# Weight loads in halves and on two issuers, the last low parts on VectorE, the last output in two banks, instruction orders redrawn

### What is the reference?

```python
x = x + tanh(g_xattn[0]) * wkv(layernorm(x), ctx)      # softmax-like recurrence over the tokens
h = fwht(layernorm(x) * SU_ug) / 64                    # Walsh-Hadamard transform, 256
h = silu(h @ W_gate.T * (Wscale_g * 64)) * (h @ W_up.T * (Wscale_u * 64))      # 1024 wide
x = x + tanh(g_ffn[0]) * (fwht(h * SU_dp) / 64) @ W_down.T * (Wscale_dp * 64)
q = layernorm(x) / sqrt(256)
x = x + tanh(g_xattn[1]) * softmax(where(mask, q @ ctx.T, -1e30)) @ ctx        # 0 where all is masked
f = layernorm(x); p = softmax(f @ Wg.T); e = argmax(p)                         # 8 experts of rank 64
x = x + tanh(g_ffn[1]) * B[e] @ (A[e] @ f) * 4 * p[e]
```

### What does the change do?

Loads: SyncE issues x of group 0, then gate and up in halves of 512 columns, each half with a semaphore of its own; ScalarE issues the Hadamard matrix, the identity, the vectors and group 0's context. The rest of x and context is cut into group 1 and the others. End: the low parts of groups 6 and 7 are made by VectorE; the last group's second sequence goes to a bank of its own (`output_last`), and its two sequences are combined and stored one by one. The orders of all five engines are drawn anew, in the loop too. The helpers `last_butterfly` and `weight_pair` are defined and not called; the tile `pair` holds the expert weights' fp16 parts.

```diff
+        def output_bank(g, b):
+            return (up_p[0], gate_p[0])[isinstance(g, int) and g == GROUPS - 1 and b]
...
             sp.dma_start(x_all[:, 0:GW], x_tok[:, 0:GW]).then_inc(x0_in, 16)
-            sp.dma_start(vec[:, :], vecs).then_inc(vec_in, 16)
-            sp.dma_start(ident[:, :], ident_in).then_inc(ident_arrived, 16)
-            sp.dma_start(v_all[:, 0:GW], ctx_chan[:, 0:GW]).then_inc(v0_in, 16)
-            sp.dma_start(had[:, :], hadamard).then_inc(had_in, 16)
-            sp.dma_start(raw_gate[:, :, :], w_gate_t).then_inc(gate_in, 16)
-            sp.dma_start(raw_up[:, :, :], w_up_t).then_inc(up_in, 16)
+            for c in range(2):
+                sp.dma_start(raw_gate[:, :, c * 512:(c + 1) * 512], w_gate_t[:, :, c * 512:(c + 1) * 512])\
+                    .then_inc(gate_in[c], 16)
+            for c in range(2):
+                sp.dma_start(raw_up[:, :, c * 512:(c + 1) * 512], w_up_t[:, :, c * 512:(c + 1) * 512])\
+                    .then_inc(up_in[c], 16)
             sp.dma_start(raw_down[:, :, :], w_down_t).then_inc(down_in, 16)
-            sp.dma_start(x_all[:, GW:], x_tok[:, GW:]).then_inc(rest_in, 16)
-            sp.dma_start(v_all[:, GW:], ctx_chan[:, GW:]).then_inc(rest_in, 16)
+            sp.dma_start(x_all[:, GW:2 * GW], x_tok[:, GW:2 * GW]).then_inc(next_in, 16)
+            sp.dma_start(v_all[:, GW:2 * GW], ctx_chan[:, GW:2 * GW]).then_inc(next_in, 16)
+            sp.dma_start(x_all[:, 2 * GW:], x_tok[:, 2 * GW:]).then_inc(rest_in, 16)
+            sp.dma_start(v_all[:, 2 * GW:], ctx_chan[:, 2 * GW:]).then_inc(rest_in, 16)
...
-            with sp.Fori(0, GROUPS) as g:
+            with sp.Fori(0, GROUPS - 1) as g:
                 store(g)
-            sp.wait_ge(stored, 16 * GROUPS)
+            for b in range(GB):
+                sp.wait_ge(S["out_dve"], after("out_dve", f"x4_{b}", GROUPS - 1))
+                sp.dma_start(out_tok[:, ((GROUPS - 1) * GB + b) * D:((GROUPS - 1) * GB + b + 1) * D],
+                             x_all[:, ((GROUPS - 1) * GB + b) * D:((GROUPS - 1) * GB + b + 1) * D])\
+                    .then_inc(stored, 16)
+            sp.wait_ge(stored, 16 * (GROUPS + GB - 1))
...
-            mask_low(6, 1)
-            mask_low(6, 0)
             root4(7)
-            mask_low(7, 0)
-            mask_low(7, 1)
...
+            act.dma_start(had[:, :], hadamard).then_inc(had_in, 16)
+            act.dma_start(ident[:, :], ident_in).then_inc(ident_arrived, 16)
+            act.dma_start(vec[:, :], vecs).then_inc(vec_in, 16)
+            act.dma_start(v_all[:, 0:GW], ctx_chan[:, 0:GW]).then_inc(v0_in, 16)
...
-            def weight_squares(w, k):
+            def weight_squares(w, c):
                 raw, arrived, done = ((raw_up, up_in, up_squared), (raw_gate, gate_in, gate_squared))[w]
-                if k == 0:
-                    act.wait_ge(arrived, 16)
-                squares(squared[:, w, k * INTER:(k + 1) * INTER], raw[:, k, :], done)
+                act.wait_ge(arrived[c], 16)
+                squares(squared[:, w, c, :, :], raw[:, :, c * 512:(c + 1) * 512], done)
...
+                if p >= 2:
+                    dve.wait_ge(S["ffn_dve"], after("ffn_dve", f"h{p - 2}", g))
...
+            def combine_last(g, b):
+                dve.wait_ge(S["moe_dve"], after("moe_dve", "coef", g))
+                dve.wait_ge(S["out_pe"], after("out_pe", f"y{b}", g))
+                nc.vector.scalar_tensor_tensor(xg(g, b), output_bank(g, b)[:, b * D:(b + 1) * D],
+                                               mcoef[:, b:b + 1], xg(g, b), ALU.mult, ALU.add)\
+                    .then_inc(S["out_dve"], 1)
...
+            def masked_low(g, j):
+                dve.wait_ge(S["moe_act"], after("moe_act", f"mhi{j}", g))
+                nc.vector.tensor_tensor(hm_h[1][:, 2 * j:2 * j + 2, :], hm_f[:, 2 * j:2 * j + 2, :],
+                                        hm_h[0][:, 2 * j:2 * j + 2, :], ALU.subtract)\
+                    .then_inc(S["moe_dve"], 1)
...
+            combine(5)
             shift4(7)
+            masked_low(6, 1)
+            masked_low(6, 0)
+            choice_factor(6)
             n4_low(7)
             largest_logit(7)
             pick(7)
             combine(6)
-            choice_factor(7)
             masked(7, 0)
             masked(7, 1)
-            combine(7)
+            masked_low(7, 0)
+            choice_factor(7)
+            masked_low(7, 1)
+            combine_last(7, 0)
+            combine_last(7, 1)
...
                     pe.wait_ge(ident_arrived, 16)
+                if isinstance(g, int) and g > 0:
+                    pe.wait_ge(S["ffn_dve"], after("ffn_dve", "lo", g - 1))
...
+                    pe.wait_ge(squares, c + 1)
                     for k in range(KH):
-                        pe.wait_ge(squares, k + 1)
-                        o = nc.tensor.matmul((down_p, mix_p)[c][:, :], ones_b[:, :],
-                                             squared[:, w, k * INTER + c * 512:k * INTER + (c + 1) * 512],
+                        o = nc.tensor.matmul((down_p, mix_p)[c][:, :], ones_b[:, :], squared[:, w, c, k, :],
...
                 if n == 0:
                     pe.wait_ge(had_in, 16)
-                    pe.wait_ge(gate_in, 16)
-                if n == 2:
-                    pe.wait_ge(up_in, 16)
+                pe.wait_ge((up_in, gate_in)[w][c], 16)
...
-                if a == j == 0 and not late(g):
+                if a == j == 0 and late(g):
+                    pe.wait_ge(S["ffn_dve"], after("ffn_dve", "h2", GROUPS - 1))
+                    pe.wait_ge(S["out_dve"], after("out_dve", "x4_1", g - 1))
+                elif a == j == 0:
 
                     pe.wait_ge(S["ffn_dve"], after("ffn_dve", "h2", g + 2))
                 if a == 0:
                     pe.wait_ge(S["moe_act"], after("moe_act", f"mhi{j}", g))
+                elif late(g):
+                    pe.wait_ge(S["moe_dve"], after("moe_dve", f"mlo{j}", g))
                 else:
                     pe.wait_ge(S["moe_pool"], after("moe_pool", f"mlo{j}", g))
                 for m in (2 * j, 2 * j + 1):
-                    output_product(g, 0, a, m)
+                    o = output_product(g, 0, a, m)
+                if isinstance(g, int) and g == GROUPS - 1 and a == j == 1:
+                    o.then_inc(S["out_pe"], 1)
 
...
-                pe.wait_ge(S["moe_pool"], after_all("moe_pool", MASK_LOW, g))
+                if late(g):
+                    pe.wait_ge(S["moe_dve"], after_all("moe_dve", MASK_LOW, g))
+                else:
+                    pe.wait_ge(S["moe_pool"], after_all("moe_pool", MASK_LOW, g))
                 for a, m in B_STEPS:
                     o = output_product(g, 1, a, m)
                 o.then_inc(S["out_pe"], 1)
 
+            def output_last(g, a, j):
+
+                if a == j == 0:
+                    pe.wait_ge(S["moe_act"], after("moe_act", "hc0", g))
+                if a == 0:
+                    pe.wait_ge(S["moe_act"], after("moe_act", f"mhi{j}", g))
+                else:
+                    pe.wait_ge(S["moe_dve"], after("moe_dve", f"mlo{j}", g))
+                for m in (2 * j, 2 * j + 1):
+                    o = output_product(g, 1, a, m)
+                if a == j == 1:
+                    o.then_inc(S["out_pe"], 1)
+
             n1_transposed(0)
             prep(0)
-            column_sums(1)
             prep(1)
             prep(2)
+            prep(3)
+            column_sums(1)
+            prep(4)
             y_transposed(0)
-            prep(3)
             column_sums(0)
-            prep(4)
-            n2_transposed(0)
             down_cross()
             prep(5)
+            n2_transposed(0)
+            prep(6)
             gate(0, 0)
             gate(0, 1)
-            prep(6)
-            up(0, 0)
             up(0, 1)
             n1_transposed(1)
+            up(0, 0)
             prep(7)
             gate(0, 2)
-            gate(0, 3)
             transform_down(0)
             transform_down(1)
+            up(0, 2)
+            gate(0, 3)
             transform_down(2)
+            transform_down(3)
             up(0, 3)
-            transform_down(3)
-            up(0, 2)
+            down_first(0, 0, 0)
+            down_first(0, 0, 1)
             y_transposed(1)
-            down_first(0, 0, 0)
-            moe_cross_sums()
-            down_first(0, 0, 1)
             down_first(0, 0, 2)
             down_first(0, 0, 3)
             down_first(0, 1, 0)
+            moe_cross_sums()
             down_first(0, 1, 1)
             down_first(0, 1, 2)
             down_first(0, 1, 3)
             down_second(0, 0)
             down_second(0, 1)
             n2_transposed(1)
+            n1_transposed(2)
+            gate(1, 0)
+            up(1, 0)
+            gate(1, 1)
+            n3_transposed(0)
             score_masks(0)
-            gate(1, 1)
-            gate(1, 0)
-            n1_transposed(2)
-            up(1, 0)
```

(176 more changed lines are left out.)

188 lines of the change are left out of this document (93 added, 95 removed), and 28 rows, old and new, of the table GROUP_STEPS.

### What does the profiler show before the change?

The page is one execution under the profiler, slowest core; times in us unless marked ns, Lnnn a source line. Parts: engine busy times, 40 slices in busy tenths (PEclk is TensorE's granted clock), DMA queues, the critical chain, the costliest instruction groups (busy, mean ns, idle before and its releaser), DMA issues.

```text
span 263.9 us, 6143 instructions
## 1 busy us (share of the span) xinstructions
PE 240.2 (91%) x2022; PEld 197.7 (75%) x2022; DVE 210.0 (80%) x543; ACT 157.0 (60%) x347; POOL 143.8 (54%) x141
## 2 busy tenths in 40 slices
PE   0599999989979999999999999999999999998673
PEld 0244775769868988798879888889789889997452
DVE  3588889879978998899789988998899875565461
ACT  2755668489637944695369626962596266626440
POOL 5369979746863782278326841684168412640411
PEclk9999999999999999999999999999999999999999
DMA  6999500000000000100010001000100010000011
GB/s 181 406 437 413 214 0 1 2 0 1 2 0 4 0 2 1 41 0 0 0 40 0 0 0 40 0 0 0 40 0 0 0 40 2 0 2 22 20 40 40
DMA packets 3344, 13.14 MB, mean 50 GB/s; under 512 B 633, under 2 KB 1017, under 8 KB 2562
## 3 DMA queue, kind: packets, MB, share of 16 engines
q1 hardware_dynamic: 3330, 12.96, 12.6%
HBM read 10.87 MB, written 2.10 MB: 49 GB/s over the span
## 4 chain that ended last, share of the span: by engine, by line
PE 75%; DVE 11%; ACT 3%; issue 3%; DMA 3%; POOL 1%; DVEq 1%; SPq 1%; POOLq 0%
PE gate_p L1456 19%; PE up_p L1456 14%; PE down_p L1590 14%; PE up_p L1691 7%; DMA raw_gate<-w_gate_t 3%; PE mix_p L1658 3%; PE tp_b L1450 3%; PE mix_p L1642 2%; PE tp_a L1450 2%; PE gate_p L1506 2%; DVE st L892 2%; ACT n L565 1%; DVE n2h L1151 1%; DVE x_all L1166 1%; PE tp_a L1469 1%
## 5 line engine op out<-in xcount | busy, mean ns | idle before, releaser
L565 ACT ACTIVATE n<-x_all,shift,rstd 128x256 f32 (+1 forms) x64 | 35.1, 599 | 45.1 <-DVE shift L921 34.5
L362 POOL TENSOR_TENSOR rstd<-var,neg_half 128x2 f32<-128x2 f32 x32 | 22.4, 700 | 63.7 <-DVE var L909 58.3
L1590 PE MATMUL down_p<-down_h,h_h 128*128 128x256 f16 x384 | 48.3, 273 | 0.1
L1456 PE MATMUL gate_p<-n2h,gate_h 128*128 128x256 f16 x384 | 45.6, 273 | 2.4 <-DVE n2h L1151 2.4
L1456 PE MATMUL up_p<-n2h,up_h 128*128 128x256 f16 x384 | 45.2, 273 | 0.0
L1456 PEld LDWEIGHTS gate_p<-n2h,gate_h 128*128 128x128 f16 x384 | 37.1, 98 | 9.1 <-DVE n2h L1151 4.0
L464 POOL TENSOR_TENSOR h_h<-h_f,h_h 128x512 f16<-128x512 f32 x32 | 36.9, 1159 | 10.9 <-ACT h_h L702 10.9
L1456 PEld LDWEIGHTS up_p<-n2h,up_h 128*128 128x128 f16 x384 | 37.6, 98 | 5.8 <-issue 1.7
L1590 PEld LDWEIGHTS down_p<-down_h,h_h 128*128 128x128 f16 x384 | 37.4, 98 | 5.5 <-DVE down_h L1105 0.4
L892 DVE BATCH_NORM_STATS2 st<-x_all 128x6 f32 (+1 forms) x64 | 24.0, 417 | 6.9 <-DMA x_all<-x_tok 4.0
L477 POOL TENSOR_TENSOR hm_h<-raw_gate,hm_h 128x512 f16<-128x512 f32 x16 | 18.4, 1159 | 19.3 <-ACT hm_h L731 19.3
(11 more groups left out here) (204 smaller groups left out, 408.9 us busy)
## 6 DMA issues: line engine op xcount, KB each, us to landing
c_all<-ctx_tok SPq DMA_DIRECT2D x1, 2048.0 KB, 22.8
out_tok<-x_all SPq DMA_DIRECT2D x8, 256.0 KB, 2.0
x_all<-x_tok SPq DMA_DIRECT2D x1, 1792.0 KB, 15.6
v_all<-ctx_chan SPq DMA_DIRECT2D x1, 1792.0 KB, 18.8
raw_gate<-w_gate_t SPq DMA_DIRECT2D x1, 1024.0 KB, 7.7
raw_up<-w_up_t SPq DMA_DIRECT2D x1, 1024.0 KB, 9.8
raw_down<-w_down_t SPq DMA_DIRECT2D x1, 1024.0 KB, 11.8
a_w<-a_t SPq DMA_DIRECT2D x1, 512.0 KB
```

The source lines that it names most:

```text
L362: nc.gpsimd.tensor_tensor(dst, src, exponent, ALU.pow).then_inc(done, 1)
L565: nc.scalar.activation(dst[:, b, :], xg(g, b), ACT.Identity, bias=shift[k][:, b:b + 1], scale=rstd[k][:, b:b + 1])\
L1456: o = nc.tensor.matmul(dst, lhs(a), rhs(b), start=first and n == 0, stop=last and n == 2)
L1590: o = nc.tensor.matmul(down_p[:, b * D:(b + 1) * D], h_h[a][:, m, b * T:(b + 1) * T], down_h[w][:, m, :], start=a == w == m == 0, stop=(a, ...
```

### How fast was the old version?

| | before |
|---|---|
| median of 3 runs | 266.0 us |
| profiled execution, its own time | 265.69 us |
| its span | 263.9 us |
| TensorE (PE) busy | 240.2 us, 91% |
| VectorE (DVE) busy | 210.0 us, 80% |
| ScalarE (ACT) busy | 157.0 us, 60% |
| GpSimd (POOL) busy | 143.8 us, 54% |
| chain that ended last | PE 75%, DVE 11%, ACT 3%, issue 3%, DMA 3%, POOL 1% |
| granted TensorE clock | 1.00 over the whole span |

### What was expected?

The prediction took TensorE to bound the kernel, with gains only at the two ends. Its terms, 1.6 + 0.7 + 1.9 + 2.5 = 6.7 us, were to turn 266.0 into 259.3 us, range 256.5 to 262.8.

### Faster or slower?

The edit saved 0.57% of the run time.

The changed kernel takes 265.0 us (median of 20 executions, 262.84 to 266.37), the kernel before 265.8 us (20 executions, 265.14 to 268.08). The ratio is 0.9943, 95% interval 0.9918 to 0.9968: 0.6% faster, where 2.5% were forecast. The profiled execution took 263.94 us, with a span of 262.1 us.

The account below looks back on a forecast made before the run.

Parts of the forecast that it names:

- The start: Set-up: with half a gate behind x, the first weight product starts right behind the first transposes; 2.0 us off, counted as 1.6.
- Idle time at 60 to 80 us: First groups: TensorE idles 1.75 us; group 2's first transpose ahead of group 1's gate products fills about 0.7 us.
- The readout of group 7: Near the end: twelve of group 5's output products move behind it, other products partly fill two waits; 1.9 us.
- The last products: End: last low parts on VectorE ready 0.9 us earlier, fewer products remaining (1.1), split combine and store (0.5); together 2.5 us.
- The loop: Five loop passes: TensorE busy 98.79 of 100 us, so a new order has about 1 us per 100 to win; none counted.
- The strongest way to slower: Loop: TensorE waits once per pass by 1.6 us, five passes lose 8.0, time 267.3 us; slower by over 0.5%: chance 0.04.

### Why was the prediction wrong?

The direction was right, the size was not: 6.7 us were forecast, 0.8 us came. **The main cause is that TensorE's idle or freed time was counted as time won in places where TensorE waited for the other engines. Even with four places of the start mended, the logits of group 0 start at 78.1 us, no earlier than before the change, where 2.3 us were to be won; the readout of group 7 starts 0.1 us earlier in place of 1.9. The second cause is that the redrawn orders put new waits into TensorE's list, and behind these its clock falls to half in most executions: with these four places of the start mended and nothing else, the kernel took 262.1 us against 265.0, with the clock at 1.00 in four of four executions.** So about half of the missing 5.9 us, 2.9, was in those waits and falls; the other half was never there to be won, and would have been 5 us without the 2.0 of the loop, which the forecast put at nothing.

- **The start was to win 1.6 us, because half a gate lands early.** It lost. The gate half did land early, but the vectors landed at 7.7 us (4.4 before), ScalarE runs its list in order, and so the first norm started at 8.14 us, not 6.62. TensorE's weight products began 0.7 us earlier in place of 2.0. GpSimd's new order put a product that needs the down matrix, landed at 15.7 us, ahead of the WKV numerator, and the WKV output came 1.5 us later; TensorE waited 2.56 us for column maxima that VectorE could only take behind it. With the vectors issued first alone the WKV output moved by 0.4 us; with the fifth weight product moved alone, what had stood behind the wait started at 25.27 us against 25.29. With both, the GpSimd product moved back and group 2's transpose behind a gate product, group 0's logits started at 78.1 us against 80.1. The step that failed even then is that an earlier first weight product shortens the start: in this last kernel it began 1.9 us earlier than before the change (9.06 against 10.97), and the logits began at the same time (78.09 against 78.12). TensorE waited for the WKV output and the column maxima in place of the gate matrix.
- **The late vectors are a matter of their place in the queue.** They were issued at 1.66 us, behind the Hadamard matrix and the identity and beside the gate halves, and took 6.0 us; issued first, they took 3.8 us and were used at 4.55 us. The Trainium skill says in "DMA: Bandwidth & Descriptors", section "Queues, rings and completion order", that each DMA engine takes turns between the queues that have work, packet by packet. The trace agrees in so far as ScalarE's 0.61 MB went by a queue of their own while SyncE's loads went by another, with the DMA engines 96% busy at 4 to 10 us.
- **Idle time at 60 to 80 us was to give 0.7 us.** The idle time was there, in waits of 1.07 and 0.63 us at 76 to 78 us and not where the transpose moved, and it shrank to 0.20 and 0.63. But the transpose that was moved ahead of the gate products, at 57.7 us, waited 1.75 us for a norm where the gate product had waited 1.31, and behind this wait the clock was 0.50 at 58 to 61 us. The fall cost 1.5 us: from the transpose of group 1's norm to the logits it was 24.9 us with it, and 23.4 in a later run with the same order in which the clock stayed at 1.00 there (one execution each), against 23.8 before the change. So without the fall the term would have been 0.4. With the moved transpose put back the fall was gone, yet the logits moved by only 0.3 us, since a wait of 0.83 us for the next norm swallowed the rest.
- **The readout of group 7 was to come 1.9 us earlier, because products moved behind it.** It came 0.14 us earlier. The failed step is that TensorE's work was counted as its limit there. With 16 of group 5's output products (1.75 us) gone from ahead of them, group 6's logits waited 1.21 us for their low part, which VectorE makes behind a residual and its statistics: these had been hidden behind the products. TensorE's busy time at 230 to 240 us fell from 9.84 to 8.79 us, so the room became idle time. With the products moved back, the readout was 0.38 us later.
- **The last products were to give 2.5 us.** From group 7's logits to the end of the span it became 10.6 us (251.49 to 262.1) from 12.5 (251.37 to 263.9), so 1.9 us in an execution without a fall there: the mechanism was right, the size was not. From the readout to these logits 0.3 us were lost, behind the new wait of 1.77 us. The second low part ended at 258.22 (257.53 + 0.69) against 258.58, 0.4 and not 0.9 earlier, because VectorE put three small steps between the two. The fewer products behind it and the split combine and store gave the rest.
- **No step of mine looked at the clock.** TensorE is busy 0.23 of the 2 us at 246 to 248 us (1.56 before). The changed kernel's ten slowest executions took 265.8 us against 263.8. That they have a second fall behind this stretch is taken from two other runs with the same end and the same mean clock, 0.986: there 14 products take 3.19 us in place of 1.69, and from the readout to the end of the span it is 20.0 and 20.1 us in place of 18.4. Three things keep TensorE idle there, and each shows only when the one ahead of it is taken away: the wait for the combine (1.77 us), then for group 6's low parts on VectorE (2.56 us), then for the norm of a transpose that stands ahead of 14 ready products (1.73 us). With all three undone, on top of the four places of the start, TensorE was busy 1.80 of the 2 us, the clock was 1.00 in six of six executions, and the kernel took 262.5 us, against 264.0 with the third left in. That is no less than the 262.1 with the start alone put back. The Trainium skill says in "TensorE: Matmul & The Clock Gate", "Part 1: The HAM clock gate", that the throttled state is the default and activity lifts it, and under "A second HAM failure mode" it tells of a kernel in which frequent short idle times between groups of products make the clock swing between its two levels. The trace agrees in that no single wait ahead of a fall was over 2.6 us in any profile.
- **The loop was to give nothing.** It gave 2.0 us in five passes, 26.4 us a pass against 26.8. TensorE's idle time was read as all the room that there was, about 1 us per 100. Between group 0's and group 5's logits that idle time fell by 0.9 us (1.21 to 0.32), as four waits of about 0.3 us for n2's low part went and one of 0.3 for the expert choice came; the experts' products now stand behind the transpose of n2. The other 1.1 us came out of TensorE's busy time, 132.71 to 131.62 us for the same work in another order. Why it shrank, no run shows.
- **The strongest way to slower was wrong too:** the loop made TensorE wait less, not more.

What stays open: what decides in which execution the clock falls. The changed kernel with only its start mended kept the wait of 1.76 us at the end, and its four executions show no fall; with that start and a wait of 1.73 us in another place all six do. In another run the clock fell behind the wait of 2.56 us that ends at 25 us; in the changed kernel's profile it stayed at 1.00 there. The kernel before shows a fall in 19 of the 60 executions whose clock is on record, each of which took 267.5 us or more, against 266.4 or less.

### What carries over to other kernels?

A move of an instruction in one engine's list is judged by what stands behind it: ask whether its inputs come later than those of its followers, as with a norm behind a parameter load, a numerator behind a weight, or a transpose ahead of ready products. Work taken from before a chain's end shortens the chain only if the chain waited for the engine; read which release ends each wait before counting busy time as time to win. And where TensorE runs thin for a few microseconds, look at the granted clock in several executions, not in one: the profile shown here held one fall, and the mean clock of the slower half of the executions speaks for two.

### What did the hardware show that was not expected?

- What a fall of the clock costs could be read at two places. The one at 58 us made a transpose and a gate product take 3.6 us (57.68 to 61.27) in place of 1.9 (59.24 to 61.17 in an execution of the same order without it) and group 0's logits 1.5 us later; the one at the end cost 1.6 us from the readout to the end of the span (20.0 against 18.4).
- With the start mended and the end's first wait taken away, the next came out (2.56 us), and with that one gone a third (1.73 us), with medians of 263.5 and 264.0 us and a fall in all twelve executions; with the third gone as well the clock stayed. But the clock also stayed in the four executions that had the mended start and the first wait as it was.
- The first weight products start slow in both kernels. In the changed one the weight loads, which mark the products' spacing, stand 0.86 us apart (11.10 to 11.96) and from 13.53 on 0.43, at a granted clock that is shown as 1.00. How long this lasts differs between executions: with the first product started at 9.10 us the eighth was done at 15.09, only 0.3 us earlier than with a start at 10.25, but in another run with a start at 9.06 at 14.25. So part of an earlier start can be lost in slow products, which the clock column doesn't show.
